# Audio tower on one core: h1 statistics moved behind the normalisation of queries and keys, and each engine given its own loop bounds

## What was changed

On VectorE, the statistics of h1 (`g_statistics`, tile j-5) and the normalisation of queries and keys (`normalised`, tile j-2) change places. The loop bounds, which were common to all engines (steps 10 to 25, four turns), become arguments of each engine: TensorE and ScalarE loop over steps 7 to 30 in six turns, VectorE and GpSimd over steps 10 to 29 in five turns, SyncE over steps 6 to 25 in five turns. The steps outside a loop are written out as before.

```diff
--- before.py
+++ after.py
@@ -153,10 +153,11 @@
 
         START = -MAX_AHEAD
         END = tiles - MIN_AHEAD
-        FIRST = RING - MIN_AHEAD
-        LAST = FIRST + (tiles - MAX_AHEAD - FIRST) // RING * RING
-
-        def run(eng, order):
+
+        def run(eng, order, first, ahead=0):
+
+            last = first + (tiles - ahead - first) // RING * RING
+
 
             def step(j, s):
                 def at(ahead, job):
@@ -164,12 +165,12 @@
                         job(j + ahead, s + ahead)
                 order(at)
 
-            for j in range(START, FIRST):
+            for j in range(START, first):
                 step(j, j)
-            with eng.Fori(FIRST, LAST - RING + 1, RING) as j:
+            with eng.Fori(first, last - RING + 1, RING) as j:
                 for u in range(RING):
-                    step(j + u, FIRST + u)
-            for j in range(LAST, END):
+                    step(j + u, first + u)
+            for j in range(last, END):
                 step(j, j)
 
         def back(eng, done, n, m, tiles_back):
@@ -211,7 +212,7 @@
                 at(3, load)
                 at(-6, store)
 
-            run(sp, order)
+            run(sp, order, -MIN_AHEAD, MAX_AHEAD)
             for n in range(RING):
                 sp.wait_ge(out_sent[n], 16 * len(range(n, tiles, RING)))
 
@@ -286,7 +287,7 @@
                 at(-5, residual1)
                 at(-1, rope_cosine)
 
-            run(pool, order)
+            run(pool, order, RING - MIN_AHEAD)
 
         @block.scalar
         def _(act):
@@ -441,7 +442,7 @@
                 at(-3, o_weight_high)
                 at(-1, norm_ln)
 
-            run(act, order)
+            run(act, order, 1 - MIN_AHEAD)
 
         @block.vector
         def _(dve):
@@ -637,8 +638,8 @@
                 at(-3, den_inverse)
                 at(-3, attn_normalised)
                 at(-2, norm_inverse)
+                at(-2, normalised)
                 at(-5, g_statistics)
-                at(-2, normalised)
                 at(-4, attn_low)
                 at(-1, rope_sine)
                 at(0, qk_centred)
@@ -661,7 +662,7 @@
                 at(0, hT_low)
                 at(0, v_centred)
 
-            run(dve, order)
+            run(dve, order, RING - MIN_AHEAD)
 
         @block.tensor
         def _(pe):
@@ -836,7 +837,7 @@
                 at(-2, mixing)
                 at(-2, attended)
 
-            run(pe, order)
+            run(pe, order, 1 - MIN_AHEAD)
 
 
 def kernel(x, L0_tok_W, L0_tok_b, L0_attn_Wqkv, L0_attn_Wo, L0_attn_bo,
```

## What the kernel has to compute

```python
def reference(x, W, b, Wqkv, Wo, bo, w_re, w_im, bias):
    # tokeniser: mean of 4 frames, Fourier features of the position, dense layer
    h = einsum('bmi,oi->bmo', concat([mean4(x), fourier(pos)], -1), W) + b      # (64, 64, 256)
    # attention: 16 heads of 16 over 64 tokens
    q, k, v = split(layernorm(h) @ Wqkv, 3)
    q, k = rope(q), rope(k)
    q = q / sqrt(sum(q * q, -1) + 1e-6)
    k = k / sqrt(sum(k * k, -1) + 1e-6)
    h1 = h + softmax(q @ k.T / 4) @ v @ Wo + bo
    # mixing: fft along the features, sparse complex matrix, inverse fft
    return h1 + real(ifft(fft(layernorm(h1)) @ (w_re + 1j * w_im))) + bias
```

## Where the time went without the edit

| what | before |
|---|---|
| time, median of 3 runs | 292.04 us (291.19 to 292.37) |
| profiled execution | 293.27 us, its span 291.7 us |
| TensorE matmul, busy | 271.7 us (93% of the span) |
| VectorE, busy | 232.4 us (80%) |
| ScalarE, busy | 186.0 us (64%) |
| GpSimd, busy | 185.2 us (63%) |
| chain that ended last | PE 77%, issue 2%, DVE 1%, ACT 1% |
| longest wait of VectorE | h (L538) for TensorE, 18.4 us in 30 waits |
| granted TensorE clock, mean | 0.979 |

### Its profile

One profiled execution on the slowest core, in us unless ns is written; L12 is line 12 of the kernel. 1 busy time (PEld: TensorE's weight loads), 2 busy tenths in 40 slices (PEclk: granted clock), 3 DMA queues, 4 the chain that ended last, 5 costly groups with the idle time before them and its releaser, 6 DMA issues.

```text
span 291.7 us, 12279 instructions
## 1 busy us (share of the span) xinstructions
PE 271.7 (93%) x4506; PEld 234.0 (80%) x4506; DVE 232.4 (80%) x715; ACT 186.0 (64%) x456; POOL 185.2 (63%) x235
## 2 busy tenths in 40 slices
PE   7759988999999999999999999999999999999773
PEld 7448866788888888888888888888888888887663
DVE  0445668889988888888888998888898888888664
ACT  2142666677767677777767766666777776677521
POOL 1554536777776676667777777667777777765422
PEclk9966999999999999999999999999999999999998
DMA  7942210202233222221222232222222200000001
GB/s 230 385 167 74 72 54 25 74 3 93 93 93 92 93 92 95 92 89 52 70 79 76 86 90 90 90 90 90 90 90 92 85 29 21 21 19 21 22 20 54
DMA packets 11553, 24.01 MB, mean 82 GB/s; under 512 B 1340, under 2 KB 7038, under 8 KB 11518
## 3 DMA queue, kind: packets, MB, share of 16 engines
q1 hardware_dynamic: 10032, 22.02, 23.1%
q10 hardware_dynamic: 1486, 1.51, 1.6%
HBM read 19.34 MB, written 4.19 MB: 81 GB/s over the span
## 4 chain that ended last, share of the span: by engine, by line
PE 77%; issue 2%; DVE 1%; ACT 1%; DVEq 0%
PE banks L672 46%; PE banks L678 11%; PE banks L787 11%; PE banks L775 6%; PE banks L798 2%; DVE h1T_lo L531 0%; ACT q_mask L412 0%; DVE qk_n L592 0%; DVE y L631 0%; DVE o_lo L522 0%; ACT h1T_hi L368 0%; ACT o_hi L362 0%; DVE g_mv L619 0%; DVE g_bn L615 0%; DVE g_ve L623 0%
## 5 line engine op out<-in xcount | busy, mean ns | idle before, releaser
L250 POOL TENSOR_TENSOR h_rs<-eps_t,minus_half 128x1 f32<-128x1 f32 x32 | 17.5, 548 | 73.4 <-DVE eps_t L550 73.4
L672 PE MATMUL banks<-w_hi,hT_hi 128*128 128x512 f32 (+1 forms) x128 | 48.8, 381 | 3.2 <-DVE hT_lo L516 2.0
L387 ACT ACTIVATE qk<-banks 128x512 f32<-128x512 f32 x32 | 19.2, 600 | 46.9 <-PE banks L672 46.9
L274 POOL TENSOR_TENSOR by_cos<-qk,const 128x512 f32<-128x512 f32 x32 | 41.2, 1286 | 6.9 <-ACT qk L387 6.9
L231 POOL TENSOR_TENSOR pair_sum<-x_in 128x512 f32<-128x512 f32 x32 | 41.6, 1300 | 6.0 <-DMA x_in<-x 5.9
L419 ACT ACTIVATE e<-banks 128x1024 f32<-128x1024 f32 x32 | 32.9, 1028 | 18.0 <-PE banks L775 18.0
L672 PE MATMUL banks<-w_hi,hT_lo 128*128 128x512 f32 (+1 forms) x128 | 43.4, 339 | 0.0
L672 PE MATMUL banks<-w_lo,hT_hi 128*128 128x512 f32 (+1 forms) x128 | 43.3, 338 | 0.0
L787 PEld LDWEIGHTS banks<-v_one,e 64*64 64x64 f32 x2048 | 33.0, 134 | 5.8 <-issue 5.7
L787 PE MATMUL banks<-v_one,e 64*64 64x17 f32 x2048 | 36.2, 208 | 0.3
L672 PEld LDWEIGHTS banks<-w_hi,hT_hi 128*128 128x128 f32 x128 | 24.2, 189 | 6.8 <-DVE w_lo L449 1.6
(11 more groups left out here) (89 smaller groups left out, 787.0 us busy)
## 6 DMA issues: line engine op xcount, KB each, us to landing
x_in<-x SPq DMA_DIRECT2D x32, 512.0 KB, 3.6
out<-y SPq DMA_DIRECT2D x32, 128.0 KB, 1.7
w_raw<-w_qkv SPq DMA_DIRECT2D x1, 512.0 KB, 5.2
dft_sb<-dft ACTq DMA_DIRECT2D x1, 384.0 KB, 3.5
w_raw<-w_tok ACTq DMA_DIRECT2D x1, 256.0 KB, 5.4
w_raw<-w_qkv SPq DMA_DIRECT2D x1, 256.0 KB, 6.7
w_freq<-w_re ACTq DMA_DIRECT2D x1, 256.0 KB, 8.8
w_raw<-w_o SPq DMA_DIRECT2D x1, 256.0 KB, 9.3
```

Source lines behind the costliest of these rows:

```text
L274: nc.gpsimd.tensor_tensor(by_cos[:, m % PAIR].rearrange("p (h d) -> p h d", d=HD), qk[:, m % PAIR].rearrange("p (h d) -> p h d", d=HD), ro ...
L672: mm = nc.tensor.matmul(ps, a[:, c, :], w[:, c, first:first + width], start=(c == 0 and k == 0), stop=(c == C - 1 and k == 2))
```

## A guess before measuring

TensorE was taken to set the pace, with VectorE nearly level. 292.0 + 3.0 for the reorder + 0.9 for the loops = 295.9 us, range 290.8 to 298.5.

## Timing with the edit

Change in run time: +1.1%.

| | before | after |
|---|---|---|
| time, median of 4 runs each | 291.9 us (291.19 to 292.37) | 295.0 us (294.44 to 295.4) |
| ratio, with its 95% interval | | 1.0107 (1.008 to 1.0134) |
| profiled execution | 293.27 us, its span 291.7 us | 295.05 us, its span 293.2 us |
| scores of tile 4 to scores of tile 29 (25 steps) | 65.37 to 261.80: 196.4 us | 64.07 to 263.71: 199.6 us |

The account below looks back on a forecast made before the run.

Parts of the forecast that it names:

- Who is level with whom: Steady state: TensorE, 93% busy, sets the pace at 7.78 us a tile; VectorE nearly level, embedding's load 0.06 after its low half.
- How much later: VectorE behind the moved statistics: all that follows comes 0.18 + 0.34 - 0.43 = 0.09 to 0.15 us later.
- The earlier normalised tile: Normalisation on VectorE ends up to 0.2 us earlier, but its reader, the transposition, has other TensorE work ahead.
- The other side: TensorE held by the normalised tile: up to 0.08 us saved a step, later low half in slack; 290 us, faster 0.17.
- The size of the reorder: VectorE's delay, taken as 0.12 us over some 25 full steps, adds 3.0 us.
- The loops: Entries and back branches: 11 turns at 0.15 against 4 at 0.30 give 0.45, up to 2.1 us; 0.9 taken.
- half-and-half split of 0.30: A step across a back branch takes 0.30 us more; half assumed each side's own, so 0.15 a turn.

## Afterwards

### Why the prediction was right

The forecast was 295.9 us (290.8 to 298.5), slower, from 3.0 us for the reorder and 0.9 for the loops; 295.0 was measured, 3.1 us above the kernel before. The main cause of these 3.1 us is the reorder on VectorE. It puts the normalisation directly behind the inverse norm that it needs, so VectorE has nothing to issue for a moment, and everything behind it, down to the low half of the pooled tile that TensorE waits for, comes later in each step: a step takes 7.90 us instead of 7.79. With the reorder alone the kernel took 294.38 us against 292.14 (+2.2 us once both are put at the same mean clock of TensorE, which is meant by "at equal clock" below); with another instruction, the low half of the attention output, put into the gap and the statistics left behind the normalisation it took 292.77 (+0.3 us) and steps of 7.79. In both kernels, and in those before and after the change, TensorE's weight load for the embedding comes 0.05 to 0.06 us after that low half has ended.

- **Who is level with whom.** It was said that TensorE sets the pace but VectorE is level with it. Right, and ScalarE is, too, which was not seen. In the kernel before, ScalarE's high half of the pooled tile ended at 174.17 us, VectorE's low half started at 174.21, ended at 174.63 and TensorE's weight load for the embedding came at 174.69. With the statistics moved quite away from this stretch, to behind the write of y, VectorE was early, ScalarE held the low half at the same place, and steps stayed at 7.79.
- **How much later.** The forecast put the low half 0.09 to 0.15 us later, from a wait of at least 0.18, a hand-over of 0.06 and 0.34 for the statistics behind, less the 0.43 of before. Measured 0.12 (2.20 for 2.08 us after the inverse norm started), and 0.10 to 0.11 a step. Two sizes inside it were off and cancelled, which is luck: the wait was 0.27, not 0.18 to 0.24, so that the attention output's low half came 0.19 us later; and 0.07 of that was absorbed, since before the change the pooled tile's low half was waiting for ScalarE.
- **The earlier normalised tile.** The forecast gave its earlier end no value, because its reader has other TensorE work ahead of it. This reason was wrong. Before, TensorE did wait for it: its weight load came 0.35 us after that of the pooled tile (173.00 to 173.35), after the change 0.21 (149.14 to 149.35). The value was nil all the same. The transposition of h1 behind it (`h1_transposed`) also waits for the low half of the attention output of the next tile, which now ended at 149.89, and its weight load came at 149.94: the 0.14 us were lost there again, and the stretch from the pooled tile's load to that of v took 0.97 us for 0.95.
- **The other side.** The forecast's strongest way to a faster kernel was this earlier tile with slack at the low half, 290 us. Its first half was so: TensorE did wait for the normalised tile. But the low half had only 0.07 us of slack, the time that VectorE waited for ScalarE's high half, against 0.19 us by which VectorE came later; and being earlier than ScalarE, with the statistics moved away, gained nothing.
- **The size of the reorder.** 0.12 us over 25 steps was to give 3.0 us; it was 2.2. The interior steps lost 0.10 to 0.11, and the steps at the entry and at a turn 0.04 to 0.07 only (8.15 for 8.08 at one, 8.17 for 8.12 at another). Both the size and the count of full steps were too high; why a step at a turn loses less is open.
- **The loops.** Taken as 0.9 us, measured 1.1 us with the bounds alone. The 0.9 was picked between 0.45 and 2.1 without a working of its own, so that it came near is partly luck. The picture behind it holds: the four engines turned at the same steps before, and their delays hid behind each other. With the new bounds alone, the turn of VectorE and GpSimd (a step of 7.94 us) and that of TensorE and ScalarE (8.04) fall into different steps, and there are eleven entries and turns for four (VectorE's entry shows nothing, a step of 7.80). With TensorE and ScalarE put back to VectorE's bounds, the 25 steps from the scores of tile 4 to those of tile 29 took 196.35 us instead of 196.74. The half-and-half split of 0.30 was right for VectorE's turns (0.10 to 0.15) and too low for those of TensorE and ScalarE (about 0.25). The turns make 0.6 us of the 1.1 in the trace, where the forecast's term was for the turns alone; what makes the rest was not found, and SyncE's bounds are not it: tried alone, they cost nothing.

The two parts add up: 2.2 and 1.1 make 3.3, against 3.2 us for the whole change at equal clock.

The Trainium skill, "VectorE: DVE Perf Modes", section "The DRAIN you can't avoid", says that a next VectorE instruction which is not held starts earlier than behind the full flush of the pipeline. The trace agrees: `qk_n`, which needs nothing of the statistics in front of it, started 0.34 us after their start, 0.08 before they ended (164.77, 164.85). Behind the inverse norm that it waits for, it started 0.09 us after that one's end (148.45, 148.54). So the wait for the direct neighbour costs some 0.17 us a time here (0.08 and 0.09). The same section reports that a semaphore after each of a row of copies costs nothing extra; no run here tests an increment without a wait.

### What to carry to other kernels

Count an order on an in-order engine by pairs: an instruction that needs nothing of its predecessor overlaps its end, one that waits for it doesn't, and an independent instruction between the two is then partly free. Before an instruction is moved up, look at what stood between it and its producer, and follow what comes behind it down to the next wait of the engine that sets the pace. Where each engine has its own loop, take a turn as a cost of its own for each set of steps at which any of them turns. Turning in the same steps saved 0.4 us over 25 steps here, but the kernel's whole time did not show it clearly (+0.8 us over the kernel before, against +1.1, each sure to about 0.3).

### What the runs showed of the hardware

- A VectorE instruction directly behind its producer starts 0.09 us after the producer's end (148.45 to 148.54 in the kernel after); behind an independent one it starts 0.08 us before that one's end (164.85 and 164.77 in the kernel before). With this gap the low half of the attention output came 0.19 us later.
- A turn of the hardware loop over four steps (some 550 matmuls) costs the step 0.10 to 0.15 us when VectorE and GpSimd turn alone, about 0.25 when TensorE and ScalarE do (with the old order on VectorE), and about 0.30 when all turn at once. With the reorder, where VectorE holds up each step, it is 0.24 to 0.27 for VectorE and GpSimd and 0.13 to 0.19 for TensorE and ScalarE. The step that leaves the loop showed nothing of the kind (214.93 to 222.72 in the kernel before, 7.79 us).
- Less code to load (0.23 MB for 0.38 on the queue q8, with all the new bounds) went with no gain that the times show; it was not varied by itself.
- Executions of one kernel differ by some 2 us with the clock granted to TensorE (means of 0.973 to 0.994 in the kernel before). In the profiles the low clock lies mostly 15 to 29 us from the start: between 15 and 22 us it was 0.63 of full speed in the kernel before, with TensorE busy for 4.26 of 7 us, and 0.95 in the kernel after, with 3.23 of 7. With the loop bounds alone it also fell to 0.72 between 274 and 280 us. Two single profiled spans that differ by less than 2 us can't be compared without it.
